# Edge stage of a graph-attention kernel: another order of the slot on TensorE, VectorE and ScalarE

## The diff under test

On ScalarE the loads of block numbers, ring offsets and the landing count into registers become a function of their own (`asrc_regs`) ahead of `exps`. On TensorE `node_max` and both `turn_oh` go ahead of `turn`, `turn_max` moves from behind the fourth to behind the second sum, and `spread` moves from the end to before the last two sums. On VectorE `blocks` (the register load for `weigh`, `rescale` and `accumulate`) moves from ahead of the first `weigh` to the slot before, ahead of `accumulate([0])`; `last_marks`, `last_max` and the first `last_max_part` move forward among the steps of the node maximum, and the last two `accumulate` fall between the parts of `last_max_part`.

```diff
+                row = {}
+
+                def asrc_regs(t, r, n):
+                    row["upto"] = act.value_load(btab[:, bass.ds(t * RW + RW - 1, 1)], min_val=1, max_val=NWIN)
+                    row["b"], row["off"] = row_regs(act, regs_d, t)
+
                 def take_asrc(t, r, n):
-                    upto = act.value_load(btab[:, bass.ds(t * RW + RW - 1, 1)], min_val=1, max_val=NWIN)
-                    _, off = row_regs(act, regs_d, t)
-                    act.wait_ge(landed, upto)
+                    off = row["off"]
+                    act.wait_ge(landed, row["upto"])
...
                 def take_adst(t, r, n):
-                    b, _ = split_regs(act, regs_d)
+                    b = row["b"]
...
                 slots(act, NBATCH, PH, [
-                    (2, scale_old), (2, exps), (0, take_asrc), (0, copy_mask), (1, copy_oht(0)), (1, copy_oht(1)),
+                    (2, scale_old), (0, asrc_regs), (2, exps), (0, take_asrc), (0, copy_mask), (1, copy_oht(0)), (1, copy_oht(1)),
                     (0, one_hots), (0, one_hots_out), (1, one_hots_f32), (0, take_adst)])
...
                 slots(pe, NBATCH, PH, [
-                    (0, turn), (1, node_max), (1, turn_oh(0)), (1, turn_oh(1)), (2, total(0)), (2, total(1)), (2, total(2)), (2, total(3)),
-                    (0, turn_max), (2, total(4)), (2, total(5)), (1, spread)])
+                    (1, node_max), (1, turn_oh(0)), (1, turn_oh(1)), (0, turn), (2, total(0)), (2, total(1)), (0, turn_max),
+                    (2, total(2)), (2, total(3)), (1, spread), (2, total(4)), (2, total(5))])
...
                 slots(dve, NBATCH, EIR, [
                     (0, edge_marks), (0, scan_marks), (2, with_dst), (2, alpha), (2, less_max), (2, bounded),
-                    (0, one_hot(0)), (0, one_hot(1)), (0, shift_bias), (2, blocks),
+                    (0, one_hot(0)), (0, one_hot(1)), (0, shift_bias),
                     (2, weigh([0])), (3, accumulate([2])), (2, weigh([1])), (2, weigh([2])), (1, presence), (2, zeroed), (2, rescale),
-                    (1, candidates), (0, scan), (1, of_superstep), (1, with_adst), (1, leaky), (1, running), (1, final), (1, before),
-                    (1, node_max_part(0)), (2, accumulate([0])), (1, change), (1, node_max_part(1)), (1, node_max_part(2)), (1, node_max_part(3)),
-                    (2, accumulate([1])), (0, last_marks), (0, last_max), (0, last_max_part(0)), (0, last_max_part(1)),
-                    (0, last_max_part(2)), (0, last_max_part(3))])
+                    (1, candidates), (0, scan), (1, of_superstep), (1, with_adst), (0, last_marks), (1, leaky), (1, running), (1, final),
+                    (1, before), (1, node_max_part(0)), (1, change), (1, node_max_part(1)), (1, node_max_part(2)), (0, last_max),
+                    (1, node_max_part(3)), (0, last_max_part(0)), (1, blocks), (2, accumulate([0])), (0, last_max_part(1)),
+                    (2, accumulate([1])), (0, last_max_part(2)), (0, last_max_part(3))])
```

## The program it belongs to

```python
h = (x @ W).reshape(N, H, C)                  # N 6250, H 8, C 32
a_src = einsum('nhc,hc->nh', h, att_src)
a_dst = einsum('nhc,hc->nh', h, att_dst)
alpha = leaky_relu(a_src[src] + a_dst[dst], 0.2)      # per edge and head
amax = segment_max(alpha, dst, num_segments=N)
ex = exp(alpha - amax[dst])
denom = segment_sum(ex, dst, num_segments=N)
attn = ex / (denom[dst] + 1e-16)
out = segment_sum(h[src] * attn[:, :, None], dst, num_segments=N)
```

## The kernel as it stood

| what | value |
|---|---|
| median of three runs | 1932.93 us (1927.35 to 1935.43) |
| the profiled execution's own time | 1928.53 us |
| its span in the trace | 1926.8 us |
| TensorE busy over the span | 1441.7 us (75%) |
| VectorE busy | 1321.4 us (69%) |
| ScalarE busy | 974.4 us (51%) |
| GpSimd busy | 923.8 us (48%) |
| VectorE busy from 400 to 1000 us | 479.0 of 600 us |
| TensorE busy from 400 to 1000 us | 424.8 of 600 us |
| granted TensorE clock from 400 to 1000 us | 0.87 |

### One profiled run, no edit

How to read it: one execution, slowest core, us unless ns; L and a number is a source line. 1 busy time by engine, 2 the same in 40 slices (tenths; PEclk the granted TensorE clock), 3 DMA queues, 4 the chain that set the end, 5 groups by cost and what they waited for, 6 DMA issues and landing times. The chain is left out here.

```text
span 1926.8 us, 43575 instructions
## 1 busy us (share of the span) xinstructions
PE 1441.7 (75%) x11515; PEld 1131.4 (59%) x11515; DVE 1321.4 (69%) x4196; ACT 974.4 (51%) x2663; POOL 923.8 (48%) x992
## 2 busy tenths in 40 slices
PE   5635777767667677667676767785936999999997
PEld 4524666656566666556565656642934667666665
DVE  6545787878778888788878888769872455445445
ACT  4654666666666666667666667613651211221121
POOL 0275766666666676666666666033002432232211
PEclk9866888888888888888888888887557999999999
DMA  6353433333333343333333334051486632233300
GB/s 210 112 144 85 111 101 97 100 96 96 97 92 97 92 104 91 89 99 97 97 92 97 100 88 102 2 185 34 110 149 210 185 88 56 95 98 83 103 6 7
DMA packets 136386, 192.53 MB, mean 100 GB/s; under 512 B 53461, under 2 KB 103488, under 8 KB 136124
## 3 DMA queue, kind: packets, MB, share of 16 engines
q0 software_dynamic: 46400, 128.83, 25.0%
q1 hardware_dynamic: 89276, 62.03, 12.0%
q10 hardware_dynamic: 576, 0.39, 0.1%
HBM read 164.75 MB, written 35.61 MB: 104 GB/s over the span
## 5 line engine op out<-in xcount | busy, mean ns | idle before, releaser
L663 POOL DMA_INDIRECT G<-table,srcs x784 | 748.0, 954 | 371.5 <-issue 218.7
L809 PE MATMUL bank<-x_sb,oh 128*128 128x264 f32 x1968 | 528.1, 426 | 5.9 <-DVE acc L1048 3.8
L809 PEld LDWEIGHTS bank<-x_sb,oh 128*128 128x128 f32 x1968 | 410.7, 217 | 83.9 <-issue 6.5
L1025 DVE TENSOR_TENSOR x_sb<-G,bank 128x1024 f32<-128x1024 f32 x246 | 292.3, 1216 | 72.2 <-issue 67.4
L767 PE MATMUL bank<-ident,scm 128*96 128x128 f32 x82 | 24.5, 299 | 372.3 <-ACT scm L682 372.3
L1628 ACT ACTIVATE G<-bank,b1s 128x465 f32<-128x465 f32 (+1 forms) x128 | 85.7, 669 | 384.2 <-PE bank L1601 384.2
L720 ACT ACTIVATE dist<-iota_n,drel 128x128 bf16<-128x128 f32 x820 | 248.6, 396 | 0.0
L767 PEld LDWEIGHTS bank<-ident,scm 128*96 128x96 f32 x82 | 10.4, 127 | 378.2 <-issue 378.2
L1569 POOL DMA_INDIRECT out<-ohT,tabs x64 | 67.8, 1059 | 282.5 <-DVE ohT L1681 270.0
L704 ACT COPY ohT<-bank 128x768 bf16<-128x768 bf16 x164 | 123.1, 802 | 116.1 <-PE bank L778 116.1
L1048 DVE TENSOR_TENSOR acc<-acc,bank 128x264 f32 x246 | 105.0, 427 | 88.4 <-PE bank L809 80.1
(11 more groups left out here) (263 smaller groups left out, 2535.0 us busy)
## 6 DMA issues: line engine op xcount, KB each, us to landing
G<-table,srcs POOLq DMA_INDIRECT x784
acc<-in_L_ffn_w SPq DMA_DIRECT2D x8, 1024.0 KB, 7.6
table<-hrow SPq DMA_DIRECT2D x49, 132.0 KB, 1.7
rows_d<-G SPq DMA_DIRECT2D x7, 899.5 KB, 13.0
out<-rows_d SPq DMA_DIRECT2D x1, 6250.0 KB
rows_d<-acc SPq DMA_DIRECT2D x6, 1024.0 KB, 8.4
G<-in_x SPq DMA_DIRECT2D x3, 1664.0 KB, 17.0
w1f<-in_L_ffn_w SPq DMA_DIRECT2D x4, 1024.0 KB, 5.3
```

What stands on the lines that cost most here:

```text
L663: pool.indirect_dma_start(Gf2[:, o:o + ROW], None, table, bass.IndirectOffsetOnAxis(srcs[:, w * SUB + j:w * SUB + j + 1], 0)).then_inc(s_g ...
L809: mm = pe.matmul(bAG[(r + u) % 2][:, 0:ROW], oh[:, r % 2, j, :], W[:, j * ROW:(j + 1) * ROW], start=(s == 0), stop=(s == SUB - 1))
L1025: dve.tensor_tensor(W4[:, u * SUB:(u + 1) * SUB].rearrange("p s h g -> p (s h) g")[:, :, 0:HC], g, e.unsqueeze(2).to_broadcast([P, SUB * H ...
```

## Measured

Change in run time: -5.0%.

The change brings the kernel from 1931.95 us to 1833.22 us (medians of four runs each): the ratio is 0.9497, with a 95% interval of 0.9482 to 0.9512. The profiled execution after took 1832.18 us, its span is 1830.5 us against 1926.8 us before. In the span the edge stage lost nearly all of it: the first and the last `scan_marks` on VectorE start at 96.0 and 1232.1 us before, at 95.7 and 1142.0 us after, so from the first to the last of the 82 slots 89.8 us went.

What follows compares the result with a forecast made beforehand. VectorE was taken to carry the edge stage's 13.8 us slot; 0.8 + 0.15, about 0.95 us a slot, gives 12.85 us, and some 75 steady slots save 71 us: 1862 us, range 1828 to 1900.

Steps and rivals of the forecast that it cites:

- the 0.8 us wait per slot for the sums: VectorE's idle time before the accumulations until TensorE's sums are done; nearly all 0.8 us a slot was expected to go.
- The first half of its reasoning: On TensorE, node maxima and one-hot turns fill the 4.0 us idle time a slot, so sums should follow the weighing.
- two long idle stretches: VectorE's idle time in 400 us: 26.8 us before the accumulations and 25.2 us of issue before the first weighing.
- the forecast 12.85 us: Edge-stage slot, down from 13.8 us by about 0.95 us; over some 75 of 82 slots, 71 us.
- The register load on VectorE: Moved between last_max_part and accumulate, it still costs most of its 0.87 us a slot; 0.15 us counted as hidden.
- ScalarE's loads: 26.9 us of issue move into ScalarE's 32.1 us wait for VectorE; scores come earlier, VectorE's work gets no shorter.
- VectorE's wait for the spread: With TensorE's new order the spread should end before VectorE asks for it; no size of its own.
- GpSimd as the floor: GpSimd's gathers in the edge stage need 11.85 us a slot, below the new slot but close; bursts eat something.

## Afterwards

### Why the time came out lower than forecast, and where the forecast's reasons failed

**Main cause.** VectorE sets the slot of the edge stage (busy for 327.5 of 400 us, with TensorE and ScalarE waiting for it), and its new order lays two chains of dependent small operations between each other. With the new orders on TensorE and ScalarE in place, exchanging VectorE's old order for the new one took the kernel from 1901.8 to 1829.2 us, 72.6 us of some 99 (register load in its old place both times). A step of 128x96 elements that reads its predecessor's result started about 0.30 us after it; between independent steps it starts 0.10 to 0.18 us after its neighbour. Summed over a slot the order saves 0.92 us: 0.75 in the steps of the chains and of what stood behind the accumulations, 0.18 at the accumulations themselves.

**The condition.** In the combinations tried, the order on VectorE pays only with TensorE's new places for `turn_max` and the spread of node maxima. With all of TensorE's old order it made the kernel slower, 2071.7 us; with only these two at their old places, 2018.5 us. The fifth of the six sums (`total(4)`) writes the bank that the batch's first accumulation has to empty, and that accumulation now comes late: TensorE stood 2.8 us a slot for it. The spread behind that sum then held up VectorE for 1.9 us a slot, `turn_max` for 0.4 us. Doing the node maxima and one-hot turns first, the part named first in the change, is worth little: with the turn of the source scores put back ahead of them the kernel took 1841.5 us, 8 us above the change, and the intervals of the two ratios overlap.

**The step that failed: "I expect nearly all of the 0.8 us wait per slot for the sums to go."** The forecast took 23.3 us of idle time before the accumulations, printed as a wait for TensorE, for a real one. The first half of its reasoning held: with the TensorE order changed alone, the first sum started 0.28 us after its weighed rows were there, and 2.4 us after them before. But the idle time ahead of the accumulations was 0.88 us a slot after 0.93 us, although the sums were now done 2.2 and 0.8 us (means) ahead of the two accumulations that show it. It is mostly an issue cost of the accumulation, which the TensorE order leaves in place, so the term of 0.8 us measured about 0.05 us. With VectorE's new order as well, and the register load in its old place, 0.62 us was left.

**The step that was missing.** The forecast said that VectorE's small operations run back to back and that no arithmetic goes away, so it looked for the gain in two long idle stretches only. Back to back was true and still not the least time: the dependence between neighbours lay mostly inside the busy time, and what shows as idle ahead of such a step is about 0.03 us. The total was near by luck: 0.92 us, most of it from a cause that the forecast did not name, stands in for the 0.8 us, most of which did not come.

**The size.** The new slot came out at the forecast 12.85 us (mean from slot to slot between 400 and 1000 us). The time fell by 99 us and not by 71 because the old slot was 13.88 us, not 13.8, so that a slot lost 1.03 us, and because all 82 slots gained and not some 75: the first ten became 14 us shorter, the other 71 steps up to the last slot 76 us. Some 6 us more lie behind the start of the last slot.

**The register load on VectorE.** Counted as 0.15 us a slot cheaper after the move. It is no cheaper, and if anything dearer: with the load put back ahead of the first weighing the kernel took 1829.2 us against 1833.2 us, and idle time at weighings and accumulations fell from 1.61 to 1.49 us a slot. Moving it away from the exponent gained nothing, since VectorE does its list in order and stood through the load at both places. Both lie behind short instructions. Behind a weighing, which lasts 1.22 us, the third accumulation shows no idle time at all; whether the load would hide there was not tried.

**ScalarE's loads.** Right: they bring nothing by themselves. New TensorE and ScalarE orders together took 1901.8 us, the TensorE order alone 1899.5 us. ScalarE's wait for VectorE simply grew, from 111.9 to 185.2 us in 600 us.

**TensorE's order by itself** brought 35 us, against the 60 us that 0.8 us in 75 slots stand for. 0.15 us a slot of it (12 us in 82 slots) is VectorE's wait for the spread at `with_dst`, whose distance from its predecessor fell from 0.28 to 0.13 us; the forecast named this wait but gave it no term. About 10 us is in the first ten slots, which took 156.9 us before and 147.0 us with that order, by the starts of `scan_marks`. The rest was not traced to a single wait.

**GpSimd as the floor.** The forecast put it at 11.85 us a slot, below the new slot. The slot ended at 12.85 us, and the gathers' waits for a free place in the ring fell from 57.1 to 31.2 us in 400 us, so the floor came nearer but was not reached.

### What to carry to other kernels

On an engine that does its list in order, count the distance from start to start of neighbouring instructions, not only idle time: a chain of small dependent steps hides a wait in its busy time, and a second, independent chain laid between its steps fills it. Then look at what the new order delays on the other engines, above all who must empty a buffer, and move what the busy engine asks for next ahead of the work that waits for that buffer; putting `turn_max` and the spread back cost 185 us here. Before a printed wait becomes a term of a sum, compare its start with the end of what it is said to wait for, and take off what the same instruction shows where its input has long been there: 0.27 to 0.40 us for these accumulations.

### What the runs showed of the hardware that was not expected

- VectorE starts an independent small instruction while the one before it still runs: 0.10 us after it, where that one lasts 0.16 to 0.18 us; a dependent one of 128x96 elements starts 0.25 to 0.30 us after its predecessor, which lasts 0.22 to 0.26 us. The Trainium skill, page "VectorE: DVE Perf Modes", section "The DRAIN you can't avoid", says that the next operation doesn't start until the pipeline has emptied, and adds that one that isn't held starts earlier; with 8 copies it found that semaphores between chained operations cost nothing extra. The trace agrees with the earlier start. For these small operations a dependent step, with its semaphore, does cost more than an independent one. That is another comparison than the page's: no run here takes the semaphore alone away, so whether the extra time is the semaphore's or the dependence's is not shown.
- An accumulation into a block whose address comes from registers has 0.27 to 0.40 us of idle time ahead of it (medians) even when its input has long been there, if it stands behind a short instruction; behind a weighing of 1.22 us it has none. What of this is the address and what the waits, no run shows.
- The granted TensorE clock from 600 to 1000 us, a mean between its levels of 1.2 and 2.4 GHz as a share of the upper one, was 0.87 before and 0.97 after. Before, the engine had one idle stretch of 4.0 us a slot, after it several of 0.3 to 1.5 us. It is not what made the time: with the register load put back the clock from 400 to 1000 us was 0.93, and the kernel was as fast; with the TensorE order alone it stayed at 0.87, and the kernel was 35 us faster.
